# A two-layer decoder on one core: SyncE's context load one tile later, and two subtractions moved from VectorE to GpSimd

## The chip, the cores and the metric

The kernel runs on one core of one Trainium2 chip. Its engines are TensorE (matrix products, and the transposition of 128x128 blocks), VectorE and ScalarE (elementwise work and reductions), GpSimd (elementwise work, away from the matrix results) and SyncE, which here only issues transfers. Each engine runs its own list of instructions in order; semaphores hold an instruction until others are done. The metric is the device time in us of one execution, as the median of several. The profile is of one execution; in its rows PE is TensorE, PEld TensorE's weight loads, DVE VectorE, ACT ScalarE, POOL GpSimd, SP or SPq SyncE, and L1828 is line 1828 of the kernel. TensorE has two clock levels, 1.2 and 2.4 GHz; rows give the granted clock as 0.50 and 1.00 of the higher one.

## The reference

The input `x` holds 64 sequences of 128 tokens with 256 numbers each, and `ctx` has the same shape. Each of the two layers adds three blocks to `x`, each of them behind a layer norm:

```python
x = x + ssm(layernorm(x))                   # layer 0: selective state space model, 8 heads, convolution of 4 taps
x = x + cross_attention(layernorm(x), ctx)  # layer 0: 16 heads, rotary tables
x = x + forget_gate_rnn(layernorm(x))       # layer 0: a recurrence over the 64 sequences
x = x + grouped_attention(layernorm(x))     # layer 1: rms norm, 16 heads, 4 of keys and values
x = x + attention(layernorm(x), ctx)        # layer 1: one head, q from x, k and v from ctx
x = x + experts(layernorm(x))               # layer 1: 8 experts, the best 2 of each token, and a shared one
```

In the first layer's cross attention, keys and values are `ctx @ Wk.T + bk` and `ctx @ Wv.T + bv`, so each tile of `ctx` is projected once per layer. The experts use two matrices up (`gate`, `up`) and one down: `silu(x @ gate.T) * (x @ up.T) @ down.T`.

## The kernel before, in words

A tile is one sequence: 128 tokens on the partitions, 256 numbers in a row. `x_res` holds all 64 tiles on the chip. The work is cut into phases with a barrier between them: `start`, `layer0`, `layer1`, `route` (which token goes to which pair of experts) and `experts`. The change touches `layer0` (the first layer) and `layer1` (the attention blocks of the second layer, and the preparation of the experts' weights).

In each of these two phases every engine has a function `step(i)`, an order written out by hand, that `pipeline` calls for i = 0, 1, 2, ...; inside, each piece of work takes the tile `b = i - k` with a `k` of its own, so that one step holds work on several tiles. The number given to `pipeline` is the largest of these lags. Steps of different engines are not tied to one another; only semaphores tie single pieces of work. An engine's wait stops everything behind it in its list.

Some matrices are multiplied in three products of two parts each (`project`, `mm3`, L177 to L179). For that ScalarE writes a high part (a copy in a shorter format) and another engine the low part, the difference between the number and its high part. That is what `lo`, `context_low` and `weights_low` do.

**First layer.** SyncE loads the tile of `ctx` into `c_ctx_` (`load_context`, L728), when the low part of the tile before is done (`c_clo`). ScalarE makes the high part (`c_context`, L1014), late in its step. VectorE makes the low part (`lo("c_c", ...)`, L1304, recorded at L1129 as `workr<-work,workr`), and TensorE projects keys and values (`c_project`, the wait for `c_clo` at L839). Other work around it: VectorE's `m_weights` (L1184) multiplies the exponents of the state space block, in two halves; the second half needs ScalarE's `m_exp` (L996). TensorE's `m_mix` (L811), in two halves, needs them, and `m_xdt`, which GpSimd makes in `scale_tokens` (L1370, and `m_xd` at L1373), behind ScalarE's `m_tokens` (L992). GpSimd's step has the reciprocal root of `r` (L291, in `inverse_root`), `rotate` (L1380), the roots of `m` and `c`, `add_bias` (L1387) and `scale_tokens`.

**Second layer.** SyncE's step issues three loads, in this order: the recurrence's output of tile i (`load_output`, L1542, when `s_head` of the tile before has read the buffer), a piece of the experts' weights (`load_weights`, L1546, tile i-2, when the low part of the piece before is done) and the context (`load_context`, L1551, tile i-2):

```python
def load_context(b):
    if past(b): e.wait_ge(S["d_vmm"], b)
    e.dma_start(d_ctx_, tile(ctx, b)).then_inc(S["d_ctx"], 16)
```

`d_vmm` of a tile is counted at the end of TensorE's `d_project` (L197, L191), the last but one piece of its step, for tile i-3. VectorE's step begins with `normed("s")` (L1839), `s_head` (L1828, which adds a row to the recurrence's output), the low part of `s_o` (L1816, which TensorE's `s_out` at L177 waits for), the maxima of two groups of scores (L634) and the low part of `s_` (L1816, which `s_project` waits for). ScalarE's exponents (L644) need the maxima; TensorE transposes them (`turn`, L663). The weights' high part is ScalarE's L1801, the low part VectorE's `weights_low` (L1894), late in its step. GpSimd has only the reciprocal roots of `g`, `d` and `s` (L291), and `add_bias` (L1986) behind that of `d`.

Of the kernel before, what the change touches and what calls it, by code (L numbers as in the profile page):

```python
# [124 lines left out]
def decoder(nc, args, xo_dram, cum_dram, table, out):  # L125
# [4 lines left out]
    with ExitStack() as stack:  # L130
# [584 lines left out]
        with phase("layer0") as block:  # L715
# [410 lines left out]
            def _(e):  # L1126
# [129 lines left out]
                def step(i):  # L1256
                    b = i - 1
                    if live(b):
                        m_relative(b, 0)
                    b = i - 4  # L1260
                    if live(b):
                        att0["normalise"](e, b, c_o_)
                    b = i - 2
                    if live(b):
                        m_residual(b)
                    b = i - 1
                    if live(b):
                        m_relative(b, 1)
                    b = i - 2
                    if live(b):  # L1270
                        row_statistics(e, "c", b, x_res[:, ds(b * D, D)], c_cols, ("m_x1", b + 1))
                    b = i - 3
                    if live(b):
                        att0["maximum"](e, b, 0)
                        att0["maximum"](e, b, 1)
                    b = i - 1
                    if live(b):
                        m_convolve(b)
                    b = i - 4
                    if live(b):  # L1280
                        lo("c_o", b, c_oT[:, 1], c_o_.rearrange("p (k t) -> p k t", k=2), c_oT[:, 0])
                    b = i - 3
                    if live(b):
                        att0["maximum"](e, b, 2)
                    b = i - 1
                    if live(b):
                        m_silu(b)
                    b = i - 2
                    if live(b):
                        c_norm(b)  # L1290
                    b = i - 3
                    if live(b):
                        att0["maximum"](e, b, 3)
                    b = i - 1
                    if live(b):
                        m_masked(b)
                        m_weights(b, 0)
                    b = i - 4
                    if live(b):
                        c_residual(b)  # L1300
                        row_statistics(e, "r", b, x_res[:, ds(b * D, D)], r_cols, ("c_x2", b + 1))
                    b = i - 2
                    if live(b):
                        lo("c_c", b, c_T[:, 1, 2:4], c_ctx_.rearrange("p (k t) -> p k t", k=2), c_T[:, 0, 2:4])  # L1304
                        lo("c_", b, c_T[:, 1, 0:2], bank[3][:, 0:D].rearrange("p (k t) -> p k t", k=2), c_T[:, 0, 0:2])
                    b = i - 3
                    if live(b):
                        att0["inverse"](e, b)
                    b = i - 1
                    if live(b):  # L1310
                        m_weights(b, 1)
                        m_gate(b)
                    b = i
                    if live(b):
                        m_current(b)
                    b = i - 1
                    if live(b):
                        m_gated(b)
                    b = i - 4
                    if live(b):  # L1320
                        r_norm(b)
                    b = i - 2
                    if live(b):
                        c_bias(b)
                    b = i - 1
                    if live(b):
                        m_root(b)
                        m_ylow(b)
                    b = i - 2
                    if live(b):  # L1330
                        c_rotate(b)
                    b = i - 5
                    if live(b):
                        r_update(b)
# [22 lines left out]
            @block.gpsimd  # L1357
            def _(e):
                e.memset(blank_end, 0.0)
                e.memset(blank, 0.0).then_inc(S["blank_ready"], 1)  # L1360
                e.wait_ge(S["blank_ready"], 1)
                e.iota(blank_end[:, 2:3].bitcast(I32), [[0, 1]], base=TOKENS, channel_multiplier=1)\
                    .then_inc(S["blank_ready"], 1)

                def scale_tokens(b):
                    x3 = m_xt_.rearrange("p (h d) -> p h d", d=HD)
                    e.wait_ge(S["m_xt"], b + 1)
                    e.wait_ge(S["m_cur"], b + 1)
                    if past(2 * b): e.wait_ge(S["m_y"], 2 * b)
                    e.tensor_tensor(m_xdt_.rearrange("p (h d) -> p h d", d=HD), x3,  # L1370
                                    c_dt.unsqueeze(2).to_broadcast([P, NH, HD]), ALU.mult).then_inc(S["m_xdt"], 1)
                    e.wait_ge(S["m_xdt"], b + 1)
                    e.tensor_tensor(m_xD.rearrange("p (h d) -> p h d", d=HD), x3,  # L1373
                                    dpar.unsqueeze(2).to_broadcast([P, NH, HD]), ALU.mult).then_inc(S["m_xd"], 1)

                def rotate(b):
                    e.wait_ge(S["c_kb"], b + 1)
                    e.wait_ge(S["c_qb"], b + 1)
                    if past(b): e.wait_ge(S["c_qtr"], b)
                    e.tensor_tensor(c_rot_.rearrange("p (h o d) -> p h o d", o=2, d=DH // 2),  # L1380
                                    c_qk.rearrange("p (h o d) -> p h o d", o=2, d=DH // 2)[:, :, ::-1, :],
                                    const[:, C_SIN:C_SIN + DH].rearrange("p (o d) -> p o d", o=2).unsqueeze(1)
                                    .to_broadcast([P, 2 * HEADS, 2, DH // 2]), ALU.mult).then_inc(S["c_rot"], 1)

                def add_bias(b):
                    e.wait_ge(S["c_xn"], b + 1)
                    e.tensor_tensor(x_res[:, ds(b * D, D)], x_res[:, ds(b * D, D)], bo2_row, ALU.add).then_inc(S["c_x1b"], 1)  # L1387

                def step(i):
                    b = i - 5  # L1390
                    if live(b):
                        inverse_root(e, "r", b, *r_cols[2:])
                    b = i - 3
                    if live(b):
                        rotate(b)
                    b = i - 2
                    if live(b):
                        inverse_root(e, "m", b, m_ss_, m_r_, "m_x1")
                        inverse_root(e, "c", b, *c_cols[2:])
                        add_bias(b)  # L1400
                    b = i - 1
                    if live(b):
                        scale_tokens(b)

                pipeline(e, 5, step)
# [129 lines left out]
        with phase("layer1") as block:  # L1535
            @block.sync
            def _(e):
# [15 lines left out]
                def step(i):  # L1553
                    b = i
                    if live(b):
                        load_output(b)
                    b = i - 2
                    if live(b):
                        load_weights(b)
                    b = i - 2  # L1560
                    if live(b):
                        load_context(b)

                pipeline(e, 2, step)
                e.wait_ge(S["s_proj"], NB)
                e.dma_start(t_table, table[:, C_END:R_END]).then_inc(S["t_table"], 16)

# [245 lines left out]
            def _(e):  # L1813
# [75 lines left out]
                    e.wait_ge(S["g_sum"], b + 1)  # L1889
                    e.tensor_tensor(tab[:, ds(b * TAB, E)], bank[5][:, D:D + E], lbb, ALU.add).then_inc(S["g_lg"], 1)  # L1890

                def weights_low(b):
                    e.wait_ge(S["w2_hi"], b + 1)
                    e.tensor_tensor(w1r[:, ds(b * NPIECE + NW, NPIECE)], w_piece, w1r[:, ds(b * NPIECE, NPIECE)].bitcast(F32), ALU.subtract)\  # L1894
                        .then_inc(S["w2_lo"], 1)

                e.memset(s_vx, 0.0)
                e.wait_ge(S["b_v"], 1)
                e.tensor_tensor(v_row, bank[5][:, 0:D], bo_row, ALU.add).then_inc(S["b_vrow"], 1)
# [2 lines left out]
                def step(i):  # L1902
# [34 lines left out]
                    b = i - 3  # L1937
                    if live(b):
                        att1["inverse"](e, b)
                    b = i - 3  # L1940
                    if live(b):
                        weights_low(b)
                    b = i - 7
                    if live(b):
                        g_logits(b)
# [35 lines left out]
            def _(e):  # L1981
                e.wait_ge(S["l1_bias"], 16)

                def add_bias(b):
                    e.wait_ge(S["d_xn"], b + 1)
                    e.tensor_tensor(x_res[:, ds(b * D, D)], x_res[:, ds(b * D, D)], dbv_row, ALU.add).then_inc(S["d_x4b"], 1)  # L1986

                def step(i):
                    b = i - 13
                    if live(b):  # L1990
                        inverse_root(e, "g", b, *g_cols[2:])
                    b = i - 11
                    if live(b):
                        inverse_root(e, "d", b, *d_cols[2:])
                        add_bias(b)
                    b = i - 8
                    if live(b):
                        inverse_root(e, "s", b, *s_cols[2:])
# [537 lines left out]
```

## Time and profile before

| | us |
|---|---|
| median of 3 runs | 3585.33 (3585.07 to 3595.01) |
| the profiled execution | 3588.54 |
| its span, first to last instruction | 3586.5 |
| TensorE busy | 3162.9 (88%) |
| VectorE busy | 2672.9 (75%) |
| ScalarE busy | 2273.4 (63%) |
| GpSimd busy | 697.3 (19%) |

The profile's second part cuts the span into 40 slices of equal length and gives each engine's busy share as a digit. In TensorE's line nearly all slices of the first layer are nines and those of the second layer are eights; the line of the granted clock has nines (0.9 or more) in the first layer and eights in the second. The shares over the whole span mix stages with different limits, so the sections below read each stage by itself. A bracket at the end of a row of a timeline is the idle time of the engine in front of that row, with what ended it.

### The profile page before, as it was taken

To read this page: it belongs to the slowest core of one execution; us is meant where nothing else is said; L and a number is where in the kernel's file an instruction comes from. 1 tells how busy PE (TensorE), PEld (TensorE's weight loads), DVE (VectorE), ACT (ScalarE), POOL (GpSimd) and SP (SyncE) were. 2 spreads that over 40 slices of the span, in tenths; PEclk is the share of its full clock that TensorE was granted. 3 is DMA by queue.
4 is the path that set the end of the run, shared out by engine and by line. 5 is a ranking of instruction groups with operands and counts; after the bars stand their busy time and mean duration, and the time that the engine had idled before them with its cause. 6 is when DMAs were issued, how large, how long until landed. Compare 5 with 4: busy or idle time off the path is not lost. (4 is left out here: it accounts for less than half of the span.)

```text
span 3586.5 us, 90255 instructions
## 1 busy us (share of the span) xinstructions
PE 3162.9 (88%) x26647; PEld 2741.3 (76%) x26648; DVE 2672.9 (75%) x7670; ACT 2273.4 (63%) x8327; POOL 697.3 (19%) x874
## 2 busy tenths in 40 slices
PE   6799999999999999999968888888888888689998
PEld 4588888888888888888857676776767767578998
DVE  5688888888888888888836666666656565788676
ACT  4577777777777777777746666666666666433333
POOL 0122222222222222222201111111111111024233
PEclk8799999999999999999988888888888888899999
DMA  5111111111111111111000000000000000022443
GB/s 194 31 50 39 42 49 39 49 41 39 52 39 42 49 39 49 42 39 52 30 17 16 18 18 18 14 18 18 14 18 14 14 18 16 11 80 106 137 137 92
DMA packets 128165, 161.51 MB, mean 45 GB/s; under 512 B 35028, under 2 KB 92001, under 8 KB 126561
## 3 DMA queue, kind: packets, MB, share of 16 engines
q1 hardware_dynamic: 117456, 126.94, 11.8%
q0 software_dynamic: 10640, 33.71, 2.4%
q8 instruction: 37, 0.61, 0.1%
q14 instruction: 32, 0.25, 0.0%
HBM read 102.60 MB, written 61.53 MB: 46 GB/s over the span
## 5 line engine op out<-in xcount | busy, mean ns | idle before, releaser
L644 ACT ACTIVATE work<-bank,att 128x128 f32<-128x128 f32 x2048 | 722.2, 377 | 224.0 <-DVE att L634 211.0
L291 POOL TENSOR_TENSOR tiny<-tiny,const 128x1 f32<-128x1 f32 x384 | 222.7, 580 | 1240.2 <-DVE tiny L309 1234.9
L644 ACT ACTIVATION_READ_ACCUMULATOR work<-bank,att 128x1 f32 x2048 | 442.5, 216 | 0.0
L634 DVE TENSOR_REDUCE att<-bank 128x4 f32<-128x512 f32 x512 | 334.6, 685 | 94.7 <-PE bank L627 94.7
L1149 DVE SCALAR_TENSOR_TENSOR work<-work,small 128x127 f32<-128x127 f32 (+2 forms) x1152 | 317.5, 345 | 75.4 <-ACT work L975 70.9
L627 PEld LDWEIGHTS bank<-work 32*128 32x128 f32 x4096 | 273.2, 202 | 120.4 <-issue 98.2
L663 PE MATMUL bank<-const,work 128*128 128x128 f32 x2048 | 338.6, 291 | 21.1 <-ACT work L644 17.9
L627 PE MATMUL bank<-work 32*128 32x128 f32 x4096 | 325.0, 301 | 35.8 <-ACT work L1728 26.1
L663 PEld LDWEIGHTS bank<-const,work 128*128 128x128 f32 x2048 | 256.7, 149 | 67.8 <-ACT work L644 29.0
L177 PE MATMUL bank<-w1r,workr 128*128 (+2 forms) x802 | 267.7, 334 | 0.3 <-issue 0.2
L177 PE MATMUL bank<-w0r,workr 128*128 128x256 f32 (+1 forms) x640 | 215.7, 337 | 35.8 <-DVE workr L1129 32.9
L197 PE MATMUL bank<-extra,w0p 128*128 128x128 f32 x1536 | 241.7, 280 | 2.7 <-ACT r_tfi_ L1041 1.8
L179 PE MATMUL bank<-w1r,workr 128*128 (+2 forms) x802 | 242.0, 302 | 0.0
L178 PE MATMUL bank<-w1r,workr 128*128 (+2 forms) x802 | 241.8, 302 | 0.0
L197 PE MATMUL bank<-d_state,w0p 128*128 128x128 f32 x1536 | 234.7, 275 | 0.0
L177 PE MATMUL bank<-w_s,workr 128*128 128x384 f32 (+1 forms) x256 | 109.2, 427 | 119.3 <-DVE workr L1816 115.3
L197 PEld LDWEIGHTS bank<-extra,w0p 128*128 128x128 f32 x1536 | 202.6, 192 | 11.2 <-ACT r_tfi_ L1041 2.1
L197 PEld LDWEIGHTS bank<-d_state,w0p 128*128 128x128 f32 x1536 | 202.8, 192 | 0.0
L179 PE MATMUL bank<-w0r,workr 128*128 128x256 f32 (+1 forms) x640 | 197.1, 308 | 0.0
L178 PE MATMUL bank<-w0r,workr 128*128 128x256 f32 (+1 forms) x640 | 196.7, 307 | 0.0
L1828 DVE TENSOR_TENSOR work<-work,rows 128x256 f32<-128x256 f32 x64 | 27.2, 425 | 220.9 <-DMA work<-recurrence_out 220.9
L197 PE MATMUL bank<-work,w0p 128*128 128x128 f32 x1536 | 185.4, 278 | 0.5 <-ACT work L961 0.5
(321 smaller groups left out, 8348.9 us busy)
## 6 DMA issues: line engine op xcount, KB each, us to landing
work<-decay_sums SPq DMA_DIRECT2D x128, 256.0 KB, 3.3
work<-pair_rows SPq DMA_DIRECT2D x91, 258.0 KB
pair_rows<-extra SPq DMA_DIRECT2D x128, 182.0 KB
work<-in_ctx SPq DMA_DIRECT2D x128, 128.0 KB, 2.0
x_res<-in_x POOLq DMA_DIRECT2D x8, 1024.0 KB, 13.9
recurrence_out<-r_xo_ SPq DMA_DIRECT2D x64, 128.0 KB, 1.7
work<-recurrence_out SPq DMA_DIRECT2D x64, 128.0 KB, 2.0
work<-in_experts SPq DMA_DIRECT2D x64, 60.0 KB, 1.9
```

The costliest lines, as they stand in the source:

```text
L177: pe.matmul(out_, lhs[0], rhs[0], start=first, stop=False)
L178: pe.matmul(out_, lhs[0], rhs[1], start=False, stop=False)
L179: return pe.matmul(out_, lhs[1], rhs[0], start=False, stop=last)
L197: last = pe.matmul(out_, w[:, k, n0:n0 + P], act[:, k, :], start=first and k == 0, stop=last_ and k == 1)
L291: e.tensor_tensor(y_, x_, const[:, C_ROOT:C_ROOT + 1], ALU.pow).then_inc(S[pre + "_rs"], 1)
L627: mm = e.matmul(sc_banks[g % 2][:, c:c + P], qT[32 * g:32 * g + 32, odd, blk, :], kT[32 * g:32 * g + 32, blk, :], start=True, stop=True)
L634: e.tensor_reduce(a_nm[:, 4 * g:4 * g + 4], sc_banks[g % 2][:, :].rearrange("p (h k) -> p h k", k=P), AX.X, ALU.max, negate=True).then_inc ...
L644: last = e.activation(Pb[g % 2][:, c * P:c * P + P], sc_banks[g % 2][:, c * P:c * P + P], ACT.Exp, bias=a_nm[:, 4 * g + c:4 * g + c + 1], ...
L663: last = e.transpose(pt_banks[g % len(pt_banks)][:, h * P:h * P + P], Pb[g % 2][:, h * P:h * P + P], ident)
L1149: last = e.scalar_tensor_tensor(out=m_acc[:, j, k:P], in0=m_raw_[:, j, 0:P - k], scalar=cw[:, j, CONV - 1 - k:CONV - k], in1=m_acc[:, j, k:P],
L1828: e.tensor_tensor(s_h_, s_xo_, v_row, ALU.add).then_inc(S["s_u"], 1)
```

## The change

It has three parts.

- Second layer, SyncE: `load_context` takes tile i-3 in place of i-2, and stands ahead of `load_weights`; the pipeline has one more step.
- Second layer: `weights_low` goes from VectorE's step (tile i-3) to GpSimd's, behind `add_bias` and ahead of the root of `s`. GpSimd's lags count differently, since its step has nothing that ties it to the other engines' counting; i-10 there falls between the tiles of `d` (i-11) and `s` (i-8).
- First layer: the low part of the context goes from VectorE's step to GpSimd's, as `context_low`, behind `add_bias` and ahead of `scale_tokens`.

The rest of the diff is the same text at another place.

```diff
                     b = i - 2
                     if live(b):
-                        lo("c_c", b, c_T[:, 1, 2:4], c_ctx_.rearrange("p (k t) -> p k t", k=2), c_T[:, 0, 2:4])
                         lo("c_", b, c_T[:, 1, 0:2], bank[3][:, 0:D].rearrange("p (k t) -> p k t", k=2), c_T[:, 0, 0:2])
...
+                def context_low(b):
+                    e.wait_ge(S["c_chi"], b + 1)
+                    e.tensor_tensor(c_T[:, 1, 2:4], c_ctx_.rearrange("p (k t) -> p k t", k=2),
+                                    c_T[:, 0, 2:4].bitcast(F32), ALU.subtract).then_inc(S["c_clo"], 1)
...
                         inverse_root(e, "c", b, *c_cols[2:])
                         add_bias(b)
+                        context_low(b)
                     b = i - 1
                     if live(b):
                         scale_tokens(b)
...
                         load_output(b)
+                    b = i - 3
+                    if live(b):
+                        load_context(b)
                     b = i - 2
                     if live(b):
                         load_weights(b)
-                    b = i - 2
-                    if live(b):
-                        load_context(b)
-
-                pipeline(e, 2, step)
+
+                pipeline(e, 3, step)
...
-                    b = i - 3
-                    if live(b):
-                        weights_low(b)
...
                         inverse_root(e, "d", b, *d_cols[2:])
                         add_bias(b)
+                    b = i - 10
+                    if live(b):
+                        weights_low(b)
                     b = i - 8
                     if live(b):
                         inverse_root(e, "s", b, *s_cols[2:])
```

## Rows read from the trace of the kernel before

**Rows 1.** Table by stretches: length, busy of PE, PEld, DVE, ACT, POOL; clock; DMA.

```profile
500.00:1500.00 1000.00, 964.45 (x8587) 834.90 (x8586) 875.90 (x2410) 759.56 (x2591) 226.09 (x262) 1.00 0.14 44
1879.77:3049.64 1169.87, 961.70 (x8037) 827.37 (x8037) 716.39 (x2206) 735.11 (x3189) 143.26 (x239) 0.86 0.06 17
2377.55:2394.93 17.38, 13.81 (x134) 11.49 (x134) 11.99 (x38) 11.96 (x53) 2.38 (x4) 1.00 0.06 19
2394.93:2413.49 18.56, 15.22 (x134) 13.07 (x134) 11.99 (x38) 12.09 (x53) 2.37 (x4) 0.91 0.06 17
...
2451.72:2473.09 21.37, 17.88 (x134) 15.81 (x134) 12.01 (x37) 12.51 (x53) 2.37 (x4) 0.76 0.05 15
```

**Rows 2.** Waits, second layer: total us, times, longest us.

```profile
DVE work L1828 <- DMA work<-recurrence_out: 220.9, 61, 5.2
...
PE bank L177 <- DVE workr L1816: 115.3, 63, 2.1
```

**Rows 3.** SyncE's waits, and timelines of SyncE and VectorE.

```profile
SPq L1551 <- PE bank L191: 979.1, 56, 19.8
...
2391.97 0.33 SPq L1551 DMA_DIRECT2D work<-in_ctx  x1
2392.83 0.34 SPq L1542 DMA_DIRECT2D work<-recurrence_out  x1
...
2394.93 0.43 DVE L1828 TENSOR_TENSOR work<-work,rows 128x256 f32<-128x256 f32 x1 [2.48 <-DMA work<-recurrence_out]
```

**Rows 4.** Timelines, one second-layer tile at full clock: start, us.

```profile
2374.80 1.16 PE L627 MATMUL bank<-work 32*128 32x128 f32 x16
...
2378.37 0.38 PE L177 MATMUL bank<-w_s,workr 128*128 128x256 f32 x1 [2.04 <-DVE workr L1816]
...
2378.23 1.28 DVE L634 TENSOR_REDUCE att<-bank 128x4 f32<-128x512 f32 x2
...
2378.95 0.37 ACT L644 ACTIVATE work<-bank,att 128x128 f32<-128x128 f32 x1 [2.20 <-DVE att L634]
```

**Rows 5.** Table by stretches, short ones at 0.50.

```profile
2397.60:2401.00 3.40, 3.40 (x15) 3.30 (x14) 1.38 (x5) 2.38 (x12) 0.55 (x1) 0.51 0.00 0
...
2414.60:2418.00 3.40, 3.40 (x16) 3.40 (x15) 2.49 (x6) 2.85 (x16) 0.00 (x0) 0.50 0.00 0
...
2425.00:2428.00 3.00, 3.00 (x17) 2.60 (x15) 1.91 (x5) 1.76 (x9) 0.00 (x0) 0.50 0.00 0
```

**Rows 6.** Timelines of GpSimd and VectorE, second layer.

```profile
2386.34 0.73 POOL L1986 TENSOR_TENSOR x_res<-x_res,rows 128x256 f32 x1 [3.88 <-DVE work L1839]
2387.55 0.55 POOL L291 TENSOR_TENSOR tiny<-tiny,const 128x1 f32<-128x1 f32 x1 [0.48 <-DVE tiny L309]
...
2392.04 0.41 DVE L1839 TENSOR_SCALAR work<-x_res,tiny 128x256 f32 x1 [0.42 <-issue]
```

**Rows 7.** Line L1129 by forms, 300 to 1500 us: ns min/median/max.

```profile
L1129 DVE TENSOR_TENSOR workr<-c_o_,workr x45: 417/419/424, 305.1 to 1474.6; 128x256 fp32r<-128x256 f32 x45
L1129 DVE TENSOR_TENSOR workr<-work,workr x45: 1065/1066/1068, 310.3 to 1479.8; 128x256 fp32r<-128x256 f32 x45
```

**Rows 8.** Timelines of four engines, first layer, about one tile.

```profile
999.86 1.22 POOL L1370 TENSOR_TENSOR work<-work,tiny 128x512 f32<-128x512 f32 x1 [0.50 <-ACT work L992]
1001.15 1.05 POOL L1373 TENSOR_TENSOR work<-work,small 128x512 f32<-128x512 f32 x1
1002.16 0.73 POOL L291 TENSOR_TENSOR tiny<-tiny,const 128x1 f32<-128x1 f32 x1
...
999.56 0.44 ACT L1014 ACTIVATE workr<-work 128x256 fp32r<-128x256 f32 x1
...
1002.46 0.71 ACT L996 ACTIVATE work<-work 128x512 f32<-128x512 f32 x1
...
1003.22 0.69 DVE L1184 TENSOR_TENSOR work<-work 128x512 f32<-128x512 f32 x1
...
1004.04 1.02 PE L811 MATMUL bank<-work 128*128 128x64 f32 x8
```

More of the change, by code:

```diff
@@ L1890, in g_logits @@
                     e.tensor_tensor(tab[:, ds(b * TAB, E)], bank[5][:, D:D + E], lbb, ALU.add).then_inc(S["g_lg"], 1)
[L1892 to L1895, printed above, removed]
                 e.memset(s_vx, 0.0)
@@ L1986, in add_bias, with weights_low @@
                     e.tensor_tensor(x_res[:, ds(b * D, D)], x_res[:, ds(b * D, D)], dbv_row, ALU.add).then_inc(S["d_x4b"], 1)
+                def weights_low(b):
+                    e.wait_ge(S["w2_hi"], b + 1)
+                    e.tensor_tensor(w1r[:, ds(b * NPIECE + NW, NPIECE)], w_piece, w1r[:, ds(b * NPIECE, NPIECE)].bitcast(F32), ALU.subtract)\
+                        .then_inc(S["w2_lo"], 1)
                 def step(i):
```

## Prediction

> **What bounds the kernel now.** I read the table by stretches first, then the waits, then single tiles in order of time. In the first layer TensorE has work for 964 of 1000 us at a granted clock of 1.00: that layer is TensorE-bound with little left. In the second layer the 60 tiles between the first and the last listed `s_head` take 1169.87 us, 19.50 us each, at a mean clock of 0.86, and no engine comes near that share: TensorE 82%, ScalarE 63%, VectorE 61% [rows 1]. Something stalls there once per tile.
>
> The waits name it: VectorE stands 220.9 us, 61 times, in L1828 (`s_head`) for the recurrence's output, and TensorE 115.3 us, 63 times, at L177 (`s_out`) for VectorE's L1816, which stands behind L1828 [rows 2]. Why does a transfer whose data were written a layer ago come late? SyncE itself waits 979.1 us for TensorE's L191 before L1551, the context load. Its order in a step is output, weights, context, and the context of tile i-2 needs `d_vmm` of tile i-3, the last large projection of TensorE's step i. Only after it comes the next step's output load: context issued at 2391.97, output at 2392.83, and VectorE starts L1828 at 2394.93, 2.48 us idle [rows 3]. So each tile's end (the projection) is chained to the next tile's start through two DMA issues and a landing.
>
> **The change part by part.**
>
> *The context one tile later.* In the new order SyncE's step i issues output(i), context(i-3), weights(i-2). Context(i-3) waits for `d_vmm` of tile i-4, which belongs to TensorE's step i-1; the next thing, output(i+1), then has nothing late before it and is issued when `s_head(i)` has emptied its buffer, at the start of VectorE's step i+1. It is wanted at the start of step i+2, a whole tile later; issue and landing took 2.1 us (2392.83 to 2394.93). The context itself is held by the same event as before, the end of the previous tile's projection, and is wanted by the next projection, most of a tile on, so it costs nothing; without that cover it would cost its landing, about 2 us a tile. The weights are issued right behind it, their `w2_lo` being several us old, and ScalarE reads them in the middle of the next step. So the wait at L1828 goes. What is late next?
>
> I lay out one tile in which the clock was full throughout (17.38 us, clock 1.00 [rows 1]). TensorE's `scores` end at 2374.80 + 1.16 = 2375.96; the row maximum L634 that needs them starts only at 2378.23, because it stands behind L1828; ScalarE's exponents follow at 2378.95 after 2.20 us idle; `s_out` starts at 2378.37 after 2.04 us of TensorE idle [rows 4]. Without the DMA, L634 can start at about 2376.0, 2.2 us earlier, and the exponents with it; `s_out` can start 2.04 us earlier, right behind the transposition before it. Both ways into the rest of the tile move by at least 2.04 us, and from the transposition of the last exponents on everything is chained to what moved. Next in line is the pair scores - maximum - exponents, as long as TensorE's own work, so no more than that goes: 17.38 - 2.04 = 15.34 us.
>
> That is a tile at full clock. The mean tile loses more: stretches at 0.50 (1.2 GHz) lie in most tiles. One begins at 2397.60, within 3 us of the start of L1828 that ended 2.48 us of VectorE's wait [rows 3, 5], and one tile on again at 2414.60 [rows 5]; the tile of 2394.93 took 18.56 us at 0.91, so one such stretch costs 18.56 - 17.38 = 1.18 us, and the tile of 2451.72 21.37 us at 0.76 [rows 1].
>
> From below, the change gives back only TensorE's idle, 115.3 us [rows 2], if the clock falls as often as now. From above, it gives 60 x (19.50 - 15.34) = 250 us, if the clock stays up. Which? TensorE's busy share would be 13.81 of 15.34 us, 90%, against 79% in today's undisturbed tile and 96% in the first layer, whose clock never fell [rows 1]. The sparse part of the tile (small matmuls with short waits between `values` and `scores`) stays, so I keep one costly stretch in every fifth tile: 15.34 + 0.2 x 1.18 = 15.58 us, and 60 x 3.92 = 235 us gained.
>
> *Weights' low parts to GpSimd.* VectorE loses one 128x120 subtraction, GpSimd gains it between `add_bias` and the `s` root. GpSimd's nearest rows are 0.55 us (one column) and 0.73 us (256 columns); I take 0.64. `add_bias` ends at 2387.07, the root would run at about 2387.8 to 2388.35 instead of from 2387.55, and is wanted by L1839 at 2392.04 [rows 6]: 3.7 us of cover, so nothing; uncovered it would be 60 x 0.64 = 38 us. On VectorE the freed time lies ahead of a wait for TensorE's next scores: nothing gained either.
>
> *Context's low parts to GpSimd, first layer.* On VectorE the moved L1129 took 1066 ns where its sister on `c_o_`, of the same size, took 419 [rows 7]: it stood against GpSimd's L1373 (1001.15 to 1002.20). Removing it frees 1.07 us per tile on VectorE, but behind the next short instructions stands L1184, which needs ScalarE's L996, ended 1003.17, and started at 1003.22 [rows 8]. No gain, then, and below nothing is excluded because TensorE's next gap, before `c_out`, hangs on the convolution, which does not move.
>
> The price is on GpSimd. `context_low` waits for L1014, ended at 1000.00, starts about 0.13 us later (L811 started 0.13 us after L1184's end) and takes the 0.73 us of a 128x256 subtraction [rows 6, 8]. Behind it are queued L1370, L1373 and the `r` root, which would end near 1003.7 (1000.13 + 0.73 + 1.22 + 1.05 + 0.55) instead of 1002.89. TensorE's first half of `m_mix` still finds `m_xdt` ready. But L1184 reads two SBUF operands, like the L1129 that was held; if GpSimd's root holds it to 1003.7, it starts 0.5 us late, and TensorE's second `m_mix` (L811 at 1004.04, L1184's end at 1003.91) waits with it, inside a stretch without a gap: 0.4 us, bounds 0 and 0.5. The unheld and the held row stand equally near, so I take 0.25: 64 x 0.25 = 16 us, bounds 0 and 32.
>
> The Trainium skill speaks against this part: SBUF - State Buffer, "SBUF: two separate sides", says that GpSimd and VectorE instructions with two SBUF inputs exclude one another from a shared pair of ports for a whole instruction. The 1066 against 419 ns agrees with it; strictly by it the term would be the upper 32 us, and the total 16 us higher.
>
> **The sum** against the profiled execution's own 3588.54 us (span 3586.5): - 235 + 16 gives 3369.5; it lies 3.2 us above the median of 3585.33, so the median of the changed kernel should be 3366 us.
>
> **The rivals.**
>
> *A, as above*: 3366, own range 3335 (all of the 250, no price in the first layer) to 3420. Chance 0.66.
>
> *B, the clock falls as often as now.* For it: today's stretches also follow the sparse part of the tile, as the one from 2425.00 [rows 5], and a shorter tile need not have fewer. Against: two of the three I followed back came right behind the wait that goes. Then only 115 us go: 3585 - 115 + 16 = 3486. Anything between 3420 and 3500 I count here. Chance 0.25.
>
> *C, the first layer loses its clock.* The stall before the second `m_mix` adds idle to TensorE where its clock was 1.00. A tile of the second layer lost up to 21.37 - 17.38 = 3.99 us to the clock; 64 tiles at that price are 255 us, with 32 of stall: 3366 - 16 + 287 = 3637, slower than before. It decides from 3.7 us a first-layer tile on (235 / 64). Against: that layer already idles 35 us in 1000, 0.95 us a tile, without a fall [rows 1]. Chance 0.03.
>
> *D, it does not do what it says*: the output load still stands behind a context load that waits for TensorE, only for an older tile. If SyncE, once behind, stays behind, the 220.9 us of wait stay and the first layer's price comes on top: 3585 + 16 = 3601. Against: the event it waits for is one TensorE step older, and SyncE's own two issues lie only 0.86 us apart [rows 3]. Chance 0.06, a third of it without the price.
>
> **How the numbers follow.** Forecast 3366. The range 3335 to 3465 holds A and the better half of B, about 8 in 10. Faster by over 0.3% (11 us, about what can be told from no change): A and B, 0.91. Slower by over 0.3%: C and most of D, 0.07. Within: 0.02.
>
> **What would show it.** Right: L1828 no longer waits for the recurrence's output; L177 no longer for L1816; tiles of 15.3 to 16.5 us and a mean clock above 0.95 in the second layer; L1129 has two groups left, GpSimd one 0.73 us group more in the first layer, and there a short wait of TensorE at L811 for L1184, with a tile of 26.6 to 27.1 us where it was 26.58 (L1129 from 310.3 to 1479.8, 44 tiles [rows 7]). Wrong: a clock still near 0.86 (B); a first-layer clock below 1.00 (C); a wait for the recurrence's output as before, or for the context at L197 or L191 (D).

## The result, and the profile after

The changed kernel takes 3364.15 us (median of 4 runs, 3361.76 to 3365.72); the kernel before took 3588.38 us beside it. The ratio is 0.9372, with a 95% interval of 0.9356 to 0.9389. The profiled execution's own time is 3365.25 us, 223.3 us less than the 3588.54 us of before. Lines of the second layer's VectorE, ScalarE and TensorE code now stand five lower: L1828 is L1833, L1816 is L1821, L1576 is L1581.

The table by stretches of the changed kernel (length; busy time of TensorE, its weight loads, VectorE, ScalarE and GpSimd; granted clock; DMA) answers to [rows 1]:

```profile
500.00:1500.00 1000.00, 963.60 (x8599) 834.57 (x8598) 858.93 (x2378) 760.65 (x2595) 239.98 (x299) 1.00 0.14 44
1880.91:2825.90 944.99, 839.89 (x8019) 713.24 (x8019) 699.83 (x2146) 714.34 (x3181) 167.12 (x299) 0.96 0.07 20
2034.95:2050.24 15.29, 13.54 (x135) 11.46 (x136) 11.72 (x37) 11.83 (x54) 2.77 (x5) 1.00 0.08 21
```

The second line is the same 60 tiles of the second layer, from the start of the fourth `s_head` to that of the last: 944.99 us for 1169.87, 15.75 us a tile for 19.50, at a clock of 0.96 for 0.86. The third is one tile at full clock: 15.29 us, where the prediction had 15.34. The first layer's 1000 us are as they were.

So the second layer gives 224.9 us. What lies ahead of these tiles takes 1.1 us longer (fourth `s_head` at 1880.91 for 1879.77), what follows 0.7 us. The spans differ by the rest, 223 us.

The waits of the changed kernel in those 60 tiles (engine and line, what ended the wait; us in total, times, longest) answer to [rows 2, 3]; these are the longest, TensorE's at L177, and those of SyncE:

```profile
DVE att L634 <- PE bank L627: 86.5, 120, 3.6
ACT work L644 <- DVE att L634: 57.9, 60, 1.8
PE bank L1592 <- ACT work L1725: 26.3, 59, 0.6
PE bank L627 <- ACT work L1733: 24.3, 56, 0.4
PE bank L698 <- issue: 22.6, 59, 0.4
PE bank L177 <- DVE workr L1821: 11.1, 59, 0.2
...
SPq L1556 <- PE bank L191: 825.4, 60, 16.5
```

The 220.9 us of `s_head` for the recurrence's output have no successor: in these tiles no such wait is left. What VectorE now waits for is TensorE's scores (L627), twice a tile. One of the two waits is new: it stands ahead of the row maximum right behind `s_head`, which waited for nothing there as long as `s_head` was late. This is the pair that the prediction named as next in line. ScalarE's 60 waits for the row maximum (L634) belong to the tile's other group of scores, some 11 us on, where ScalarE waited before the change too. TensorE's waits at L177 were 112.2 us in the same 60 tiles and are 11.1; these belong to `s_project`, which reads the second product of L1821. SyncE still waits 825 us at the context, for the same event as before; what did the harm was that the next tile's output load stood behind that wait.

Three engines in the timeline of one tile of the changed kernel (start, duration, engine and line; the wait before it in brackets), to be held against [rows 3, 4]:

```profile
2321.61 0.33 SPq L1556 DMA_DIRECT2D work<-in_ctx  x1
2321.99 1.16 PE L627 MATMUL bank<-work 32*128 32x128 f32 x16
2322.00 0.42 DVE L1833 TENSOR_TENSOR work<-work,rows 128x256 f32<-128x256 f32 x1
2322.20 0.33 SPq L1551 DMA_DIRECT2D work<-in_experts  x1
2322.34 0.42 DVE L1821 TENSOR_TENSOR workr<-work,workr 128x256 fp32r<-128x256 f32 x1
2323.05 0.34 SPq L1547 DMA_DIRECT2D work<-recurrence_out  x1
2323.08 0.44 PE L1581 MATMUL bank<-const,work 128*128 128x128 f32 x2
2323.18 1.29 DVE L634 TENSOR_REDUCE att<-bank 128x4 f32<-128x512 f32 x2 [0.42 <-PE bank L627]
2323.28 0.36 PE L177 MATMUL bank<-w_s,workr 128*128 128x256 f32 x1
```

`s_head` (L1833) starts at 2322.00 without a wait, and the output load issued at 2323.05 is the next tile's, wanted a tile on. The scores end at 2323.15 and the maximum starts at 2323.18; `s_out` (L177) follows its transposition (L1581) with no gap.

### The profile page after: what moved, and what is told of

It is laid out like the page before. It is cut to its first block and busy times, and to the rows that moved or that the text cites. A ratio compares the mean times of both kernels' runs of the same rounds, so it can differ in the third digit from the quotient of the medians.

```text
span 3363.5 us, 90349 instructions
## 1 busy us (share of the span) xinstructions
PE 3043.3 (90%) x26647; PEld 2630.4 (78%) x26648; DVE 2622.8 (78%) x7542; ACT 2253.0 (67%) x8327; POOL 747.2 (22%) x1002
## 5 line engine op out<-in xcount | busy, mean ns | idle before, releaser
L291 POOL TENSOR_TENSOR tiny<-tiny,const 128x1 f32<-128x1 f32 x384 | 214.8, 559 | 1001.9 <-DVE tiny L309 991.9
L634 DVE TENSOR_REDUCE att<-bank 128x4 f32<-128x512 f32 x512 | 335.1, 686 | 126.5 <-PE bank L627 126.3
L627 PEld LDWEIGHTS bank<-work 32*128 32x128 f32 x4096 | 257.0, 191 | 123.8 <-issue 94.0
L663 PE MATMUL bank<-const,work 128*128 128x128 f32 x2048 | 321.4, 280 | 22.6 <-ACT work L644 18.4
L627 PE MATMUL bank<-work 32*128 32x128 f32 x4096 | 306.7, 289 | 37.9 <-ACT work L1733 26.0
L663 PEld LDWEIGHTS bank<-const,work 128*128 128x128 f32 x2048 | 237.5, 142 | 76.1 <-ACT work L644 38.7
L177 PE MATMUL bank<-w1r,workr 128*128 (+2 forms) x802 | 267.7, 334 | 0.3 <-issue 0.2
L177 PE MATMUL bank<-w0r,workr 128*128 128x256 f32 (+1 forms) x640 | 215.7, 337 | 36.2 <-DVE workr L1129 33.3
L197 PEld LDWEIGHTS bank<-extra,w0p 128*128 128x128 f32 x1536 | 204.5, 194 | 11.1 <-ACT r_tfi_ L1041 2.1
L197 PEld LDWEIGHTS bank<-work,w0p 128*128 128x128 f32 x1536 | 179.5, 195 | 0.9 <-ACT work L961 0.9
L1391 POOL TENSOR_TENSOR x_res<-x_res,rows 128x256 f32 (+1 forms) x64 | 46.6, 727 | 596.0 <-DVE work L1132 596.0
```

The costliest lines, as they stand in the source:

```text
L177: pe.matmul(out_, lhs[0], rhs[0], start=first, stop=False)
L197: last = pe.matmul(out_, w[:, k, n0:n0 + P], act[:, k, :], start=first and k == 0, stop=last_ and k == 1)
L291: e.tensor_tensor(y_, x_, const[:, C_ROOT:C_ROOT + 1], ALU.pow).then_inc(S[pre + "_rs"], 1)
L627: mm = e.matmul(sc_banks[g % 2][:, c:c + P], qT[32 * g:32 * g + 32, odd, blk, :], kT[32 * g:32 * g + 32, blk, :], start=True, stop=True)
L634: e.tensor_reduce(a_nm[:, 4 * g:4 * g + 4], sc_banks[g % 2][:, :].rearrange("p (h k) -> p h k", k=P), AX.X, ALU.max, negate=True).then_inc ...
L663: last = e.transpose(pt_banks[g % len(pt_banks)][:, h * P:h * P + P], Pb[g % 2][:, h * P:h * P + P], ident)
```

## The experiments

**Which of the three parts is worth the time.** Four runs, each with part of the change. The first has the new order of SyncE alone:

```
 in the kernel before, SyncE's step
-    b = i - 2: load_weights(b)
-    b = i - 2: load_context(b)
+    b = i - 3: load_context(b)
+    b = i - 2: load_weights(b)
```

> Only SyncE's order is changed; both low-part subtractions stay on VectorE. Theory (the late output load was the whole matter): 3364 us within 5, the wait of s_head for the recurrence's output gone, second-layer tiles of about 15.75 us as in the changed kernel. Rival (the moves to GpSimd are needed too: VectorE is now nearer the path, and 60 tiles pay for the 128x120 subtraction and 64 for the held 1.07 us one): up to 60 x 0.6 + 64 x 1.07 = 104 us more, 3470 us; half of it would be 3416.

Measured: 3366.34 us (3365.59 to 3366.78), ratio 0.9372 (0.9353 to 0.9390), 60 tiles in 943.69 us. The theory holds: the new order alone gives the whole gain, to 2 us.

The second has the two moves to GpSimd and the old order (`load_weights(i - 2)`, then `load_context(i - 2)`):

> Only the two subtractions are moved to GpSimd; SyncE's order is the old one. Theory: no time in it, 3588 us within 5, s_head still waits some 220 us in all for the recurrence's output. First rival (they relieve VectorE on the path): about 3550 us or less. Second rival (the price of the first layer that the prediction put at 16 us is there): 3604 us, and a tile of the first layer of 26.8 us where it was 26.58.

Measured: 3589.51 us, ratio 0.9993 (0.9977 to 1.0008), a first-layer tile of 26.55 us. The moves change no time that can be measured, and the first layer's price of 16 us is not there: the interval reaches from 8 us faster to 3 us slower.

The third leaves the context behind the weights in the queue but takes it one tile later:

```
 in the changed kernel, SyncE's step
-    b = i - 3: load_context(b)
     b = i - 2: load_weights(b)
+    b = i - 3: load_context(b)
```

> The changed kernel, but SyncE issues the weights of tile i-2 ahead of the context of tile i-3: the context is one tile later and keeps its old place in the queue. Theory (the tile's lag alone counts: what stands ahead of the next output load is an older event): 3364 us within 5. Rival (the place ahead of the weights counts, since the weights' wait for GpSimd's low parts now stands ahead of the context, and the context comes late at the projection): a wait of TensorE for the context of up to 2 us in each of 60 tiles, up to 3484 us.

Measured: 3364.25 us (3362.85 to 3366.30), ratio 0.9368 (0.9349 to 0.9387), tiles of 15.74 us. The place ahead of the weights counts for nothing; the tile's lag is what matters.

The fourth returns the first layer's subtraction to VectorE: the call of `context_low` goes from GpSimd's step, and `lo("c_c", ...)` comes back ahead of `lo("c_", ...)`.

> The changed kernel with the first layer's low parts of the context back on VectorE. Theory (that move is worth nothing in time, as both places are covered): 3364 us within 5, a tile of 26.57 us in the first layer, the 1.07 us form of the subtraction there again. Rival A (the move has its price of 16 us, hidden by a gain elsewhere): 3348. Rival B (the move pays up to 1.07 us x 64): up to 3432.

Measured: 3364.34 us (3363.55 to 3365.35), ratio 0.9367 (0.9349 to 0.9386), a tile of 26.57 us, the subtraction at 1061 ns again. That move is worth nothing either way.

**Why the first layer paid nothing.** In this run GpSimd makes the low parts twice, so that all that follows on it comes 0.8 us later:

```
 in context_low of the changed kernel (with a new semaphore c_pad)
+    for done in ("c_pad", "c_clo"):
         e.tensor_tensor(c_T[:, 1, 2:4], ...).then_inc(S[done], 1)
+        e.wait_ge(S["c_pad"], b + 1)
```

> The changed kernel, in whose first layer GpSimd makes the low parts of the context twice, one after the other: about 0.70 us more on GpSimd ahead of its two 512-wide products. Theory (GpSimd's product with D holds a two-operand VectorE instruction until it ends; in the changed kernel it ends 0.27 us before L1184 starts and holds only the copy L653, behind which VectorE waits for ScalarE anyway): now it ends about 0.43 us after L1184's start, L1184 waits for it, TensorE's second m_mix starts up to 0.45 us later, 64 x 0.45 = 29 us: 3393, first-layer tile 27.0 us. Rival A (L1184 is not held, or TensorE has room for it): 3364 within 5, tile 26.57. Rival B (the first m_mix too comes late, more room lost): over 3400.

Measured: 3383.96 us (3380.51 to 3384.95), ratio 0.9412 (0.9389 to 0.9436); that is 19.8 us over the changed kernel. A first-layer tile takes 26.95 us for 26.55. In the profile the fourth `s_head` starts 22.0 us later (1902.91 for 1880.91), and the second layer gave back 5.2 (939.82 us for 944.99). The theory's mechanism holds, at two thirds of the 29 us expected. These are rows of GpSimd, VectorE and ScalarE from the timeline of one tile, in the changed kernel:

```profile
998.13 0.73 POOL L1377 TENSOR_TENSOR workr<-work,workr 128x256 fp32r<-128x256 f32 x1 [0.71 <-ACT workr L1014]
998.81 1.04 POOL L1369 TENSOR_TENSOR work<-work,tiny 128x512 f32<-128x512 f32 x1
999.93 1.05 POOL L1372 TENSOR_TENSOR work<-work,small 128x512 f32<-128x512 f32 x1
1000.24 0.25 DVE L651 RECIPROCAL att<-att 128x16 f32<-128x16 f32 x1 [0.35 <-ACT work L644]
1000.50 0.71 ACT L996 ACTIVATE work<-work 128x512 f32<-128x512 f32 x1
1000.53 0.61 DVE L653 COPY att<-att 128x256 f32<-128x256 f32 x1
1000.94 0.60 POOL L291 TENSOR_TENSOR tiny<-tiny,const 128x1 f32<-128x1 f32 x1
1001.25 0.69 DVE L1184 TENSOR_TENSOR work<-work 128x512 f32<-128x512 f32 x1
```

and of GpSimd, VectorE and TensorE's weight loads in the run with the subtraction made twice:

```profile
1010.62 1.54 POOL L1378 TENSOR_TENSOR workr<-work,workr 128x256 fp32r<-128x256 f32 x2 [0.72 <-ACT workr L1014]
1012.12 1.04 POOL L1369 TENSOR_TENSOR work<-work,tiny 128x512 f32<-128x512 f32 x1
1013.02 0.29 DVE L653 COPY att<-att 128x256 f32<-128x256 f32 x1
1013.24 1.05 POOL L1372 TENSOR_TENSOR work<-work,small 128x512 f32<-128x512 f32 x1
1013.74 1.09 DVE L1184 TENSOR_TENSOR work<-work 128x512 f32<-128x512 f32 x1 [0.42 <-ACT work L996]
1014.24 1.00 POOL L291 TENSOR_TENSOR tiny<-tiny,const 128x1 f32<-128x1 f32 x1
1014.89 0.97 PEld L811 LDWEIGHTS bank<-work 128*128 128x128 f32 x8 [0.38 <-DVE work L1184]
```

In the changed kernel GpSimd's product L1372 ends at 1000.98 and stretches VectorE's copy L653 from its usual 0.29 to 0.61 us. L1184 starts at 1001.25, 0.04 us after ScalarE's L996 has ended, so the stretched copy costs nothing. With the product 0.8 us later against TensorE, L653 is free, L1184 runs into it, takes 1.09 us and ends 0.54 us after it; the weight load of TensorE's second `m_mix` waits 0.38 us. That is the price that the prediction described, but the product exacts it and not the root; the kernel as it is stays 0.27 us clear of it.

**What the clock does in the gain.** In the next runs TensorE multiplies something into a free part of PSUM which nobody reads. In the kernel before, such matmuls fill the wait ahead of `s_out` and leave the late load as it was:

```
 s_out of the kernel before
+    if past(b): e.wait_ge(S["s_x4"], b)
+    for n in range(16):
+        e.matmul(bank[1][:, D:D + P], ident, ident, start=True, stop=True)
     e.wait_ge(S["s_olo"], b + 1)
```

> The kernel before, with its late output load left as it is, and sixteen 128x128 matmuls per second-layer tile in TensorE's 2 us wait ahead of s_out, about 1.8 us of work whose result nobody reads. Theory (half of the change's gain is the clock, which falls after that wait): the wait for the recurrence's output stays, the clock stays up, tiles of 17.38 to 17.6 us for 19.50: 60 x 2 = 120 us gained, 3470. Rival A (the wait itself is all, the clock falls for another reason): 3590 within 10. Rival B (the added work runs at half clock and into the tile): over 3600.

Measured: 3586.06 us, ratio 0.9982 (0.9967 to 0.9996). This run didn't tell the theories apart, as I had mis-sized the filling; one of its rows in TensorE's timeline:

```profile
2265.76 3.62 PE L1593 MATMUL bank<-const 128*128 128x128 f32 x31
```

It overran the wait of 2.04 us, and full-clock tiles took 18.2 us for 17.4. With eight, and `range(8)` the only difference:

> The kernel before, late output load and all, with eight 128x128 matmuls (unread) in TensorE's wait ahead of s_out. The run with sixteen showed 0.226 us for each (3.62 us for the sixteen), so these take 1.81 of the 2.04 us. Theory (a tile's fall follows from the thin stretch and the wait together, and with the wait filled the thin stretch still brings a fall of some 3.3 us every fourth or fifth tile): the tiles of the run with sixteen less the 0.8 us by which it overran, 19.25 - 0.8 = 18.45 us, 60 x 1.05 = 63 us gained, 3527. Rival A (the wait costs only its own length, the clock is another matter): 3590. Rival B (the wait alone brings the falls): tiles of 17.4 us, 3465.

Measured: 3486.40 us (3485.34 to 3493.70), ratio 0.9709 (0.9689 to 0.9728). Falls (stretches at a granted clock of 0.50) still come, but rarely: tiles of 17.3 us, and every sixth to eighth one of 18.9. My theory gave the wait too small a share in the falls; rival B was nearer. And with three more in the thin stretch of the tile, ahead of the gate's logits:

```
 g_logits of TensorE, and s_out as above with range(8)
     e.wait_ge(S["g_xnT"], b + 1)
+    for c in range(3):
+        e.matmul(bank[5][:, D + P:D + 2 * P], g_T[:, 0:P], g_T[:, 0:P], start=True, stop=True)
```

> The kernel before with eight unread 128x128 matmuls in the wait ahead of s_out and three more ahead of the gate's logits, in the thin stretch. Theory (thin stretch and wait together bring all falls): clock 1.00 in the second layer, tiles of 17.4 to 17.5 us with the wait for the recurrence's output still there, 60 x 2.05 = 123 us gained, 3467; that would be the clock's whole share, and the rest to 3349 the wait's own. Rival A (falls stay): 3527 to 3590. Rival B (the added work is on the path): up to 60 x 0.4 = 24 us above 3467.

Measured: 3477.92 us (3477.19 to 3479.49), ratio 0.9680 (0.9662 to 0.9698). Its 60 tiles in the table by stretches, and its wait of `s_head` in them:

```profile
1882.01:2932.84 1050.83, 967.61 (x9350) 835.96 (x9351) 722.80 (x2205) 717.48 (x3189) 142.71 (x239) 1.00 0.07 19
...
DVE work L1833 <- DMA work<-recurrence_out: 150.3, 59, 4.4
```

`s_head` still waits for the recurrence's output in every tile, TensorE's clock is 1.00, and 119.0 of 1169.87 us are gone. That is what the clock had cost, by itself and with the late load still there.

The changed kernel has falls left. This is one of them in its table by stretches, the thin part of a tile and what followed it:

```profile
2244.50:2249.60 5.10, 4.01 (x52) 3.11 (x52) 4.06 (x16) 2.79 (x11) 1.36 (x3) 1.00 0.00 0
2249.94:2256.40 6.46, 6.46 (x35) 6.06 (x36) 3.92 (x11) 3.79 (x19) 1.10 (x2) 0.50 0.00 0
```

The thin part is `values`, the logits and a few transpositions, with short waits (L698, L1592, L627 in the list of waits above). In four runs I put unread matmuls into it: three ahead of the logits, as in the last diff; three there and three ahead of `d_transpose`; one ahead of the logits; one at each place. The second place:

```
 d_transpose of the changed kernel
+    for c in range(3):     # or range(1)
+        e.matmul(bank[5][:, D + P:D + 2 * P], ident, ident, start=True, stop=True)
     for c in range(2):
         last = e.transpose(bank[5][:, c * P:c * P + P], d_xn_[:, c * P:c * P + P], ident)
```

> The changed kernel with three more 128x128 matmuls per second-layer tile, whose result nobody reads, ahead of the gate's logits: about 0.33 us of work in the 0.44 us wait ahead of the transposition of q and k. Theory (the clock falls after the thin stretch from values to scores, with 1.4 us of waits in it): fewer falls, second layer between 918 us (60 x 15.30, no fall) and 945 us (as now), total 3337 to 3364, best guess 3350. Rival A (falls have another cause): 3364 within 5. Rival B (the added matmuls lie on the path): up to 60 x 0.33 = 20 us more, 3384.

> As the run with three more matmuls per second-layer tile, and three more ahead of d_transpose, before the next scores, where TensorE waits 0.43 us: no result of them is read. Theory (the thin stretch brings the clock down): about 3340, no stretch at 0.50 in the second layer, tiles of 15.3 us. Rival A (another cause): 3364. Rival B (they lie on the path): up to 60 x 0.66 = 40 us more, 3404.

> The changed kernel with one unread 128x128 matmul per second-layer tile ahead of the gate's logits instead of three (0.23 us in a 0.44 us wait). Theory (three overran the wait by about 0.1 us a tile, 15.40 for 15.30; one does not, and is enough to keep the clock): 3348.6 - 60 x 0.1 = 3343. Rival A (one is too little, falls come back in part): 3350 to 3364. Rival B (any addition costs the same 0.1 us): 3349.

> The changed kernel with one unread 128x128 matmul per second-layer tile ahead of the gate's logits and one ahead of d_transpose: 0.23 us in each of two waits of 0.44 us. Theory (two are enough to keep the clock, and neither overruns its wait): clock 1.00, tiles of 15.30 us throughout, 924.8 - 60 x 0.1 = 919 us in the second layer, 3343 in all. Rival A (they fall short of keeping the clock, as one alone did): tiles of 15.5 us, 3350. Rival B (the one ahead of the scores lies on the path): tiles of 15.4 to 15.5 us at clock 1.00, 3349 to 3354.

Measured, with the 60 tiles from the profile:

| added per tile | time, us | ratio to before (95%) | 60 tiles, us | clock there |
|---|---|---|---|---|
| none (the changed kernel) | 3364.15 | 0.9372 (0.9356 to 0.9389) | 944.99 | 0.96 |
| 3 ahead of the logits | 3348.60 | 0.9315 (0.9292 to 0.9338) | 924.79 | 1.00 |
| 3 there, 3 ahead of d_transpose | 3353.52 | 0.9330 (0.9307 to 0.9354) | 930.21 | 1.00 |
| 1 ahead of the logits | 3350.74 | 0.9323 (0.9306 to 0.9340) | 929.62 | 0.98 |
| 1 at each place | 3342.55 | 0.9305 (0.9287 to 0.9323) | 919.14 | 1.00 |

Three ahead of the logits keep the clock, but the tiles are 15.40 us: they overrun the wait by 0.1. Six overrun by 0.2. One leaves two groups of falls in the 60 tiles (rival A of that run). One at each place keeps the clock at 1.00 and stays inside both waits: 15.29 to 15.32 us in each tile after the first eight, but for the last. The table by stretches of that run, and what is left of the two waits (26.3 and 24.3 us in the changed kernel):

```profile
1881.91:2801.05 919.14, 837.92 (x8253) 713.34 (x8253) 699.35 (x2146) 710.89 (x3181) 167.74 (x299) 1.00 0.08 21
...
PE bank L1592 <- ACT work L1729: 13.7, 59, 0.6
PE bank L627 <- ACT work L1737: 12.0, 56, 0.2
```

This version beats both kernels: 3342.55 us, 21.6 less than the changed one. No run put such matmuls into a dense part of the tile; that they have to stand in the thin part is argued from where the falls begin, and not shown.

## Why the prediction came out as it did

**The wait and what is next in line: right.** The new order alone gives the gain (3366.34 us), the tile's lag and not the queue place does it (3364.25), and the row maximum and `s_out` follow their producers at once, at 15.29 us a tile for 15.34 predicted.

**The clock: right in kind, mis-sized in the term for the falls that remain.** The prediction chose one costly stretch of 1.18 us in every fifth tile: 0.24 us a tile, 14 us in all. They cost 944.99 - 919.14 = 25.9 us, 0.43 us a tile. The tiles show how: a pattern of eleven repeats, six of 15.30 us (once eight) and then 16.14, 17.50, 15.70, 16.39 and 16.62, 5.9 us over for three falls, nearly 2 us for each. They come about as often as chosen (14 in the 60 tiles, for 12) but cost more than the tile from which I took the price. In part that is because the first of each three lasts longer: the row from 2249.94 has 6.46 us at 0.50, where the tile of the price had 3.40 [rows 5]. The second layer therefore gave 224.9 us for 235.

The gain can now be split by runs. Clock: 1169.87 - 1050.83 = 119.0 us that the falls cost before. Late load: 1050.83 - 919.14 = 131.7 us at full clock in both. Less the 25.9 us of falls that remain: 224.8. Rival B was wrong at exactly this point: the wait that went had also brought most of the falls, as filling it alone shows (tiles mostly at 17.3 us, 3486 us in all). The changed kernel's falls follow the thin part that the prediction said would stay.

The Trainium skill (TensorE: Matmul & The Clock Gate, "A second HAM failure mode: psum-queue depth-cycling") describes a kernel whose TensorE idles briefly and often between groups of matmuls until its clock swings between the two levels. The rows agree: the clock is 1.00 in the stretch from 2244.50, whose waits are all under 0.5 us, and 0.50 right behind it.

**Low parts of the weights: right.** GpSimd's row in the changed kernel, and what follows:

```profile
2315.80 0.72 POOL L1983 TENSOR_TENSOR x_res<-x_res,rows 128x256 f32 x1 [3.75 <-DVE work L1844]
2316.48 0.44 POOL L1987 TENSOR_TENSOR w1r<-work,w1r 128x120 f32 x1
2317.00 0.55 POOL L291 TENSOR_TENSOR tiny<-tiny,const 128x1 f32<-128x1 f32 x1
...
2321.67 0.41 DVE L1844 TENSOR_SCALAR work<-x_res,tiny 128x256 f32 x1 [0.42 <-issue]
```

0.44 us for an estimate of 0.64, and the root's result lies 4.1 us before it is read.

**First layer: wrong by the whole term.** Forecast 16 us (0 to 32), measured nothing: tiles of 26.55 us for 26.58, and 3364.34 us with the subtraction back on VectorE. The step that failed is the hold on L1184 by GpSimd's root. The root came beside L1184 as the prediction laid out (until 1001.54, L1184 from 1001.25), yet L1184 took its usual 0.69 us. What does hold a VectorE instruction is the 512-wide product, and that had ended. The product fell on L653 instead, which the prediction hadn't listed, and there VectorE was waiting for ScalarE anyway. So the short wait of TensorE at L811, which the prediction named as a sign of being right, did not come. By the Trainium skill's rule (SBUF — State Buffer, "SBUF: two separate sides") in its strict reading the term would have been 32 us by the prediction's estimate; the runs agree with it for the product (L653 606 ns for 295, L1184 1.09 us for 0.69) and don't for a hold of L1184 by the one-column root. The other way round they agree: with the subtraction made twice, the root stands behind L1184's start and takes 1.00 us for its usual 0.55. Why the root doesn't hold L1184 stays open.

**The sum came out closer than its terms, by luck.** In the profile the second layer gave 10.1 us less than forecast, the first layer and the run-up cost 1.1 us for 16, and the end 0.7 us for nothing: the two large misses nearly cancel, and 3369.5 for the profiled execution stands beside 3365.25. C and D are refuted by the first layer's clock of 1.00 and by the wait that is gone.

## What to carry to other kernels

On a queue that issues in order, look at what stands *ahead* of the transfer that comes late: a load that may rightly wait hurts the one behind it, and taking it from an older iteration costs nothing as long as it still lands before it is wanted. Price a wait on TensorE twice, once in its own length and once in the clock that falls after it; here the length was worth 131.7 us, and the falls had cost 119.0, of which 93.1 came back. Where only short waits in a thin stretch remain, a little unread work that fits inside them can give the clock back, but what overruns its wait is paid in every tile.

## What the runs showed of the hardware that was not expected

- Two unread 128x128 float32 matmuls per tile, some 0.23 us each, kept the clock at 1.00 and made the kernel 21.6 us faster; one was not enough (0.98).
- A GpSimd product of 512 columns stretched VectorE's copy L653, which reads one operand, too: 606 ns for 295.
- GpSimd's one-column root did not hold VectorE's two-operand L1184 (0.69 us beside it), but L1184 held the root (1.00 us for 0.55).
- GpSimd's subtraction of 120 columns took 0.44 us, less than the one-column root beside it (0.55).
